# Reordering the work between the second convolution and the first scan tile in an eight-core convolution and selective-scan kernel

**Profile.** One profiled execution on the slowest core, in us unless ns is written; L12 is line 12 of the kernel. 1 busy time (PEld: TensorE's weight loads), 2 busy tenths in 40 slices (PEclk: granted clock), 3 DMA queues, 4 the chain that ended last, 5 costly groups with the idle time before them and its releaser, 6 DMA issues.

```text
span 1557.5 us, 35009 instructions; the slowest of 8 cores (1550.4 to 1557.5 us)
## 1 busy us (share of the span) xinstructions
PE 1490.5 (96%) x13956; PEld 1170.2 (75%) x13956; DVE 1194.3 (77%) x1923; ACT 761.8 (49%) x1344; POOL 639.5 (41%) x414
## 2 busy tenths in 40 slices
PE   8999999999999997889989999999999998999999
PEld 8999999999999994444445555555555554799999
DVE  6777777776555554899999999999999999533444
ACT  0000000334433415787868787788787885254322
POOL 0000000000000001789978889889899888300000
PEclk9999999999999999999999999999999999999999
DMA  6755555256222211798778878787778788000001
GB/s 189 239 199 190 196 177 187 86 127 163 83 94 93 84 45 55 197 233 210 208 178 222 223 191 203 200 225 202 209 196 223 184 234 223 3 4 5 4 34 58
DMA packets 123347, 236.59 MB, mean 152 GB/s; under 512 B 26544, under 2 KB 109872, under 8 KB 123184
## 3 DMA queue, kind: packets, MB, share of 16 engines
q1 hardware_dynamic: 118288, 207.73, 48.9%
q10 hardware_dynamic: 4896, 26.62, 4.3%
HBM read 190.95 MB, written 43.35 MB: 150 GB/s over the span
## 4 chain that ended last, share of the span: by engine, by line
PE 43%; DVE 18%; PEld 14%; issue 14%; ACT 8%; DMA 1%; POOL 1%; DVEq 0%; PEldq 0%; ACTq 0%; SPq 0%; POOLq 0%
PE ps L266 21%; PEld ps L266 14%; PE ps L930 14%; DVE ps L668 8%; DVE da L696 4%; PE ps L767 2%; DVE da L694 2%; ACT da L658 1%; PE ps L716 1%; DMA y_pairs<-yout 1%; PE ps L459 1%; ACT L1249 1%; ACT L1246 1%; PE ps L484 1%; PE ps L481 1%
## 5 line engine op out<-in xcount | busy, mean ns | idle before, releaser
L266 PE MATMUL ps<-xparts,signs 128*128 128x392 f32 x3072 | 568.4, 347 | 6.7 <-ACT signs L1174 3.7
L266 PEld LDWEIGHTS ps<-xparts,signs 128*128 128x128 f32 x3072 | 566.9, 189 | 8.4 <-ACT signs L1174 4.2
L705 POOL TENSOR_TENSOR room<-da,bsp 128x896 f32<-128x896 f32 x224 | 441.8, 1975 | 70.1 <-DVE da L694 51.6
L696 DVE TENSOR_TENSOR_SCAN da<-da,ps 128x449 f32<-128x449 f32 (+1 forms) x336 | 355.1, 1071 | 0.0
L1374 POOL MEMSET seld<- 128x2048 f32 x1 | 1.8, 1808 | 587.8 <-DVEq L177 587.8
L310 DVE BATCH_NORM_STATS2 stats<-ps 128x6 f32<-128x392 f32 x256 | 144.9, 567 | 103.1 <-PE ps L266 103.1
L658 ACT ACTIVATE da<-da,nega 128x448 f32<-128x448 f32 x336 | 211.0, 660 | 5.9 <-DMA da<-delta_copy 5.2
L668 DVE TENSOR_TENSOR ps<-ps,bsp 128x448 f32<-128x448 f32 x336 | 204.0, 607 | 8.9 <-PE ps L646 8.7
L645 PE MATMUL ps<-parts,seld 128*128 128x448 f32 x336 | 191.9, 571 | 13.5 <-DVE da L696 12.8
L950 DVE SCALAR_TENSOR_TENSOR pv<-ps,R 128x56 f32<-128x56 f32 (+1 forms) x394 | 95.4, 242 | 130.0 <-PE ps L930 126.7
L930 PE MATMUL ps<-pv,early 128*64 128x56 f32 x6600 | 193.7, 220 | 0.8 <-ACT pv L980 0.6
(11 more groups left out here) (136 smaller groups left out, 1567.1 us busy)
## 6 DMA issues: line engine op xcount, KB each, us to landing
da<-delta_copy SPq DMA_DIRECT2D x336, 224.0 KB, 5.4
xpad<-in_x_pairs SPq DMA_DIRECT2D x31, 841.0 KB, 5.7
dsp<-delta_copy SPq DMA_DIRECT2D x112, 224.0 KB, 5.1
da<-delta_u_copy SPq DMA_DIRECT2D x112, 224.0 KB, 5.2
y_pairs<-yout ACTq DMA_DIRECT2D x30, 784.0 KB, 5.6
yin<-y_pairs SPq DMA_DIRECT2D x30, 784.0 KB, 4.9
delta_copy<-dlt SPq DMA_DIRECT2D x28, 224.0 KB, 2.0
delta_u_copy<-dlt SPq DMA_DIRECT2D x28, 224.0 KB, 6.6
```

The costliest lines, as they stand in the source:

```text
L266: mm = pe.matmul(ps[:, b * QT + q, 0:QN], signs[:, layer, kx * 2 + ab, :], xparts[:, b, part, q * QR + ab:q * QR + ab + QR, kx:kx + W], st ...
L696: v.tensor_tensor_scan(a, a, d, start, ALU.mult, ALU.add).then_inc(S["scan_done"], 1)
L705: g.tensor_tensor(prod[:, j % 8:j % 8 + 2, :], elements(j, 2, n), bsp[:, n % 2, 1:2, :].to_broadcast([P, 2, T]), ALU.mult).then_inc(S["pro ...
```

**Starting point.**

| What | Before |
|---|---|
| Median time, us (lowest to highest) | 1559.36 (1558.06 to 1560.82) |
| Profiled execution, us | 1559.31 |
| Span of the profiled core, us | 1557.5 |
| Spans of the eight cores, us | 1550.4 to 1557.5 |
| TensorE busy | 96% |
| VectorE busy | 77% |
| ScalarE busy | 49% |
| GpSimd busy | 41% |
| Mean DMA rate, GB/s | 152 |

**Computes.**

```python
def _mamba(x, in_proj_w, conv_w, conv_b, x_proj_w, dt_proj_w, dt_proj_b, A_log, D, out_proj_w):
    xz = jnp.einsum('gld,ed->gle', x, in_proj_w)
    xi, z = jnp.split(xz, 2, axis=-1)
    xc = jax.lax.conv_general_dilated(...)              # 4 taps along the sequence
    u = jax.nn.silu(xc.transpose(0, 2, 1) + conv_b)
    dt, Bm, Cm = jnp.split(jnp.einsum('gld,ed->gle', u, x_proj_w), ...)
    delta = jax.nn.softplus(jnp.einsum('glr,dr->gld', dt, dt_proj_w) + dt_proj_b)
    A = -jnp.exp(A_log)
    def step(h, inputs):
        d_t, u_t, B_t, C_t = inputs
        dA = jnp.exp(d_t[..., None] * A)                # the decays
        h = h * dA + (d_t * u_t)[..., None] * B_t[:, None, :]
        y = jnp.einsum('gdn,gn->gd', h, C_t)
        return (h, y)
    ...
    y = (ys.transpose(1, 0, 2) + u * D) * jax.nn.silu(z)
    return jnp.einsum('gld,ed->gle', y, out_proj_w)

x = _L0_conv_ref(...)   # conv, batch norm, ReLU, conv, batch norm, residual, ReLU
x = _L1_conv_ref(...)   # channel layer norm, then x + mamba(x)
x = _L2_conv_ref(...)   # grouped convolutions, which the kernel folds into one
x = _L3_conv_ref(...)   # recurrences over rows and columns, four directions
```

**Modification.**

- The preamble's order of tasks: the second layer norm's first half (lnc 1) goes ahead of u of tile 0, the z tasks go after the B and C rows, and lnv 1 and dt 1 come last, behind the first three spreads of delta times u.
- Softplus of tiles 0 and 1 no longer sums its two parts on TensorE (the task "over"); VectorE adds them from SBUF (log_direct).
- For tile 0, VectorE instead of GpSimd does ln_scale, delta_sum and delta_times_u, and it does mix_bias before them. ScalarE does the ReLU of tile 0 after the logarithm.
- For tile 1, ln_shift, dt, the logarithm, delta, delta times u, its split in a high and a low part and the stores move into the units 0 to 9 of tile 0 (tables ACT_FIRST, DVE_FIRST, POOL_FIRST, SP_FIRST). The other tiles keep their tables.
- The dummy matmuls after the second barrier write another PSUM bank, and 12 instead of 30 are issued behind lnv 0.

```diff
-WARM_A, WARM_B, WARM_C = 14, 20, 30
+WARM_A, WARM_B, WARM_C = 14, 20, 12
...
+ACT_FIRST = {0: ["shift_first"], 1: ["dt_first"], 2: ["log_first"], 8: ["high"]}
+DVE_FIRST = {3: ["log_first"], 8: ["low"]}
+POOL_FIRST = {5: ["delta_first"], 7: ["delta_u"]}
+SP_FIRST = {5: ["ln_load"], 9: ["copy", "copy_u"]}
+
+def at(table, first, left_out, tile, j):
+    names = list(table.get(j, ()))
+    if tile:
+        return names
+    return list(first.get(j, ())) + [n for n in names if n not in left_out]
...
-        AHEAD = [("lnc", 0), ("lnv", 0), ("u", 0), ("dt", 0), ("bc0", 0), ("bc1", 0), ("over", 0), ("z", 0), ("u", 1), ("z", 1),
-                 ("lnc", 1), ("lnv", 1), ("dt", 1), ("over", 1)]
+        AHEAD = [("lnc", 0), ("lnv", 0), ("lnc", 1), ("u", 0), ("dt", 0), ("u", 1), ("bc0", 0), ("bc1", 0), ("z", 0), ("z", 1),
+                 ("lnv", 1), ("dt", 1)]
...
+        def relu_after(a):
+            a.activation(drelu[:, :], tmp_bank(("dt", 0)), ACT.Relu, bias=vec_c(3)).then_inc(S["d_relu"], 1)
+
+        def log_direct(v, n):
+            v.wait_ge(S["d_ln"], n + 1)
+            v.wait_ge(S["d_less"], n + 1)
+            since(v, "delta", n)
+            v.tensor_tensor(ds1[:, :], dln[:, :], dw[:, :], ALU.add).then_inc(S["d_over"], 1)
+            v.wait_ge(S["d_over"], n + 1)
+            v.scalar_tensor_tensor(ds1[:, :], ds1[:, :], 0.0, dexp[:, :], ALU.min, ALU.add).then_inc(S["d_log"], 1)
...
# TensorE
+                if (name, n) == ("z", 1):
+                    ...
+                    for j in range(LEAD["du"]):
+                        spread_du(pe, 0, j)
...
# ScalarE
-            a.preload_act_table_set("silu_and_others")
             ln_shift(a, 0)
+            act_task(a, "lnc", 1)
+            a.preload_act_table_set("silu_and_others")
             act_task(a, "u", 0)
             a.preload_act_table_set("natural_log_exp_and_others")
             act_task(a, "dt", 0)
             log_one_plus(a, 0)
+            relu_after(a)
+            a.preload_act_table_set("silu_and_others")
+            act_task(a, "u", 1)
+            high_part(a, 0)
             for name in BC:
                 act_task(a, name, 0)
-            a.preload_act_table_set("silu_and_others")
             act_task(a, "z", 0)
-            high_part(a, 0)
-            act_task(a, "u", 1)
             act_task(a, "z", 1)
             a.preload_act_table_set("natural_log_exp_and_others")
-            act_task(a, "lnc", 1)
+            for j in range(LEAD["decay"]):
+                decay(a, 0, j)
             act_task(a, "lnv", 1)
-            decay(a, 0, 0)
-            act_task(a, "dt", 1)
-            log_one_plus(a, 1)
-            for j in range(1, LEAD["decay"]):
-                decay(a, 0, j)
-            ln_shift(a, 1)
...
# VectorE
+            ln_scale(v, 0)
             mix_place(v)
-
             v.wait_ge(S["mixed"], 1)
-            log_sum(v, 0)
+            mix_bias(v)
             v.memset(ps[:, DU_BANK:DU_BANK + 4, 1:2], 0.0)
             v.memset(ps[:, DU_BANK:DU_BANK + 4, T + 2:T + 3], 0.0).then_inc(S["cleared"], 1)
+            ln_sum(v, 2)
+            log_direct(v, 0)
+            v.wait_ge(S["d_relu"], 1)
+            delta_sum(v, 0)
+            delta_times_u(v, 0)
             low_part(v, 0)
-            mix_bias(v)
-            ln_sum(v, 2)
             for j in range(LEAD["drive"]):
                 drive(v, 0, j)
-            log_sum(v, 1)
...
# GpSimd
-            ln_scale(g, 0)
-            delta_sum(g, 0)
-            delta_times_u(g, 0)
             ln_scale(g, 1)
-            delta_sum(g, 1)
```

More of the change, by code:

```diff
@@ L191, in build @@
             "prep", "cleared", "wdt_mm", "ready", "zeroed", "x_summed", "x_relu", "centred", "squared", "var_copied", "rstd", "scaled",
-            "xn_ready", "tmp_done", "u_ready", "sz_ready", "d_abs", "d_relu", "d_exp", "d_ln", "d_w", "d_less", "d_log",
+            "xn_ready", "tmp_done", "u_ready", "sz_ready", "d_abs", "d_relu", "d_exp", "d_ln", "d_w", "d_less", "d_over", "d_log",
             "delta", "delta_u", "high", "split", "dlt_stored", "du_stored", "pool_driven", "bc_ready", "du_spread", "exp_done",
@@ L502, in act_task @@
                 a.activation(dabs[:, :], src, ACT.Abs, bias=vec_c(3)).then_inc(S["d_abs"], 1)
-                a.activation(drelu[:, :], src, ACT.Relu, bias=vec_c(3)).then_inc(S["d_relu"], 1)
+                if n:
+                    a.activation(drelu[:, :], src, ACT.Relu, bias=vec_c(3)).then_inc(S["d_relu"], 1)
                 a.wait_ge(S["d_abs"], n + 1)
@@ L1054, in _ @@
                         load_du(sp, n, i)
-                    for name in SP_AT.get(j, ()):
+                    for name in at(SP_AT, SP_FIRST, ("copy", "copy_u", "ln_load"), tile, j):
                         if name == "ln_load":
@@ L1100, in _ @@
             barrier(pe, 2)
-            keep_warm(pe, 0, 12)
+            keep_warm(pe, 4, 12)
             for name, n in AHEAD:
@@ L1111, in _ @@
                 if (name, n) == ("lnc", 0):
-                    keep_warm(pe, 0, 12)
+                    keep_warm(pe, 4, 12)
                 if (name, n) == ("lnv", 0):
[L1114 to L1121, removed]
+                    keep_warm(pe, 4, WARM_C)
+                if (name, n) == ("z", 1):
+                    pe.wait_ge(S["zeroed"], 1)
+                    pe.wait_ge(S["mixed"], 1)
+                    pe.wait_ge(down_in, 16)
+                    pe.wait_ge(S["bias_step"], 1)
+                    for j in range(LEAD["du"]):
+                        spread_du(pe, 0, j)
             for tile in range(TILES):
@@ L1215, in _ @@
             ln_relu(a, 1)
+            ln_shift(a, 0)
+            act_task(a, "lnc", 1)
             a.preload_act_table_set("silu_and_others")
-            ln_shift(a, 0)
             act_task(a, "u", 0)
@@ L1242, in _ @@
                         decay(a, n, i)
-                    for name in ACT_AT.get(j, ()):
+                    for name in at(ACT_AT, ACT_FIRST, ("high",), tile, j):
                         if name == "silu":
@@ L1249, in _ @@
                                 a.preload_act_table_set("natural_log_exp_and_others")
+                        elif name == "shift_first":
+                            ln_shift(a, 1)
+                        elif name == "dt_first":
+                            act_task(a, "dt", 1)
+                        elif name == "log_first":
+                            log_one_plus(a, 1)
                         elif name == "high":
@@ L1336, in _ @@
                     scan(v, tile, j)
-                    for name in DVE_AT.get(j, ()):
-                        if name == "gate":
+                    for name in at(DVE_AT, DVE_FIRST, ("low",), tile, j):
+                        if name == "log_first":
+                            log_direct(v, 1)
+                        elif name == "gate":
                             if tile:
@@ L1391, in _ @@
                         times_c(g, tile, j - 1)
-                    for name in POOL_AT.get(j, ()):
-                        if name == "delta_u":
+                    for name in at(POOL_AT, POOL_FIRST, ("delta_u",), tile, j):
+                        if name == "delta_first":
+                            delta_sum(g, 1)
+                        elif name == "delta_u":
                             if tile + 1 < TILES:
```

**Estimate beforehand.** A chain of small dependent steps on all engines bounds the kernel until the first scan, VectorE afterwards. 12.6 us gained minus 6.0 in tile 0 leaves 6.6 us, giving 1552.8 us, range 1548.0 to 1557.5.

**Effect.** Run time stayed within half a per cent, down by 0.21%.

The changed kernel takes 1556.82 us, against 1559.55 us for the kernel before in the same set of runs (22 runs of each, medians). The ratio is 0.9979, with a 95% interval of 0.9970 to 0.9988: the change saves 3.3 us, with 1.9 to 4.7 us as its interval. The forecast was 6.6 us. A few executions of both kernels, up to 1672.5 us, ran with one die at a lower clock; the table's medians have them in, while every ratio and the medians under "Experiments" leave them out, and on that scale the changed kernel takes 1555.90 us.

A forecast was written before the change was run, and what follows sets the result against it.

The forecast's parts named there:

- The gain at the first scan: Before tile 0: delta stored 4.8 us earlier, no wait for tile 1's softplus; first scan near 617.6 us, 12.6 us gained.
- What tile 0 gives back: In tile 0: 1.2 us for log_direct, about 2.5 in units 0 to 3, about 2.3 at unit 8; 6.0 us lost.
- The two operations with which VectorE sums softplus of tile 1 (log_direct): In tile 0 on VectorE: log_direct of tile 1 costs 1.2 us.
- Units 0 to 3: In tile 0: ScalarE fits layer norm, dt and logarithm between decays, VectorE waits at unit 3; about 2.5 us lost.
- the wait for ScalarE's logarithm that the prediction had named: At unit 3 of tile 0: VectorE waits for ScalarE's work between decays, within the 2.5 us of units 0 to 3.
- Unit 8: In tile 0: low part waits for a 2.1 us product, delta times u of 1.1 us and the high part; about 2.3 us.
- Later tiles keep the gain: Behind tile 0: the 6.6 us gained is kept, since the order of the later tiles is unchanged.
- The way to the other side: In tile 0: VectorE, ScalarE and GpSimd wait in a ring, losing 17 us, giving 1563.5 us; chance of slower 0.04.

The follow-up runs named there:

- the first four experiments: Changed kernel with: tile 1's tasks before the first scan, 1551.55 us; softplus sum on TensorE, 1556.10; low part in unit 11, 1556.95; later TensorE taps, 1555.49.

**Why the prediction had the right sign and twice the gain.**

The main cause of the outcome: the first scan came 13.0 us earlier (mean of the eight cores), and tile 0 gave 11.7 us of it back, growing from 21.9 to 33.5 us between its first and its last scan. Of these, 5.0 us stand before scan 3, as the inputs of the next units had not come forward as far as the first scan: TensorE's taps ahead of the spread for unit 4 came 8.0 us earlier than before and GpSimd's product for unit 3 came 7.2 us earlier (means of the eight cores). Most of the rest are waits and slow operations of tile 1's tasks, which had made room for the early scan by moving into tile 0: 3.1 us where softplus of tile 1 stands (scans 3 to 4), and 3.3 us net in scans 4 to 9, where the low part now stands. Of 13.0 us, 1.3 us was left at the end of tile 0 and at the end of the last tile; the mean span fell by 2.0 us in the profiles and the timed kernel by 3.3 us (interval 1.9 to 4.7).

That the order inside tile 0 costs more than the early scan brings is shown by the run with the new order for tile 0 kept and tile 1's tasks put back ahead of the first scan. Its first scan came 6.4 us later than with the whole change, tile 0 took 22.1 us, and the kernel took 9.5 us less than the kernel before (interval 6.4 to 12.6). That run also gave the inputs of unit 3 the time that the whole change doesn't, so it shows the sum of the two causes and does not divide it.

- **The gain at the first scan.** Forecast 12.6 us, from an earlier store of delta and from the softplus of tile 1 leaving the preamble; measured 13.0 us. The sum was right, in part by luck, as its terms missed both ways. Means of the eight cores: the store of delta came 3.9 us earlier, not 4.8; the time from the store to the first decay was taken over unchanged and fell by 2.2 us (7.7 to 5.5); from that decay to the end of the first scan 6.9 us were won, and 7.8 were forecast. Before, ScalarE reached the first decay only behind the layer norm of tile 1, and after, the decay goes ahead of it.
- **What tile 0 gives back.** Forecast 6.0 us, measured 11.7 us. This is the term that was mis-sized, and it makes the whole miss: 12.6 - 6.0 = 6.6 us was forecast, and 13.0 - 11.7 = 1.3 us reached the end of the tile. Its parts follow.
- **The two operations with which VectorE sums softplus of tile 1 (log_direct).** They were priced at 0.6 us each, from VectorE alone. They read two operands from SBUF while GpSimd ran a product over SBUF, and took 1.44 and 2.38 us on the slowest core, 0.60 to 0.62 and 2.38 to 2.40 us on the seven others; scans 3 to 4 grew by 3.1 us against 1.2 us forecast. With GpSimd's products by C of these units cut to 32 columns they took 0.60 and 0.63 us.
- **Units 0 to 3.** Forecast 2.5 us, for ScalarE's logarithm. Measured 5.0 us, with other causes: TensorE's taps for tile 2, which stand ahead of the spread for unit 4 and wait for the layer norm of tile 1, and the store and load of delta times u for unit 3. On the slowest core the load ended the wait 0.3 us after the taps; on the seven others the taps came last, and GpSimd's product had ended 0.4 to 1.9 us before. TensorE's granted clock had fallen to 0.50 after that wait, so the four passes of the taps took 3.31 us, where four took 1.75 us at a clock of 0.95 in the kernel before. With the taps put later VectorE waited 3.7 us for GpSimd's product instead, and the kernel gained nothing over the whole change (4.5 us under the kernel before, interval 0.8 to 8.4). Only with the store and load put earlier too did scans 0 to 3 fall from 9.0 to 5.4 us, and then the wait for ScalarE's logarithm that the prediction had named appeared, with 2.6 us, and scans 3 to 4 grew from 4.6 to 6.3 us.
- **Unit 8.** Forecast 2.3 us; the wait was 3.1 us and the low part itself 0.94 us, as GpSimd's product started 0.8 us late behind its add for delta. With the low part three units later the wait went (scans 8 to 9: 1.5 us), but scans 9 to 15 grew by 4.0 us and the kernel gained nothing (2.8 us under the kernel before, interval -1.2 to 6.9): ScalarE and TensorE were held by the same chain.
- **Later tiles keep the gain.** This was right: 1.3 us at the end of tile 0, 1.3 us at the end of tile 27.
- **The way to the other side** was a ring of waits of VectorE, ScalarE and GpSimd in tile 0 that loses 17 us. By the prediction's own terms that gives 1559.4 - 12.6 + 17 = 1563.8 us, not the 1563.5 us that it states. Waits of these engines for each other are there, such as the low part's for ScalarE and ScalarE's for GpSimd, but a closed ring isn't shown, and all losses together were 11.7 us.

No repair inside tile 0 (the softplus sum of tile 1 on TensorE, a later low part, later taps, later taps with the earlier load, shorter products) moved the end by more than the runs can tell: the kernels took 2.8 to 4.8 us less than the kernel before, with intervals that all overlap that of the whole change. Only taking tile 1's tasks out of tile 0 moved it clearly.

The profiles' scans show 1.3 us and the ratio 3.3 us, as each profile is one execution and the time is that of the slowest core. In the 17 executions that the ratio counts, the eight spans of the changed kernel average 1551.7 us and the slowest of them 1554.7 us; in 29 executions of the kernel before, timed beside the first four experiments, they are 1554.5 and 1558.7 us. So the mean core gained about 2.8 us, and the slowest core stands 3.0 us over the mean instead of 4.2 us. Why the cores stand closer together is not shown.

**What to carry to other kernels.**

Work moved out of a preamble into a stage that one engine already fills was not hidden here: each moved task needs slack on every engine that it passes through, in the order in which that engine runs. Price it from rows with the same neighbours, above all for two-operand SBUF operations of VectorE beside GpSimd, and list every operand of the first few units with its own store, load and order, not only the one that was last before. When a start came 13 us earlier here, the second and third latest inputs became the limit, and taking away one wait at a time brought no gain that the runs could tell.

**What the runs showed of the hardware.**

- VectorE and GpSimd slow each other on SBUF. The same add of two SBUF operands (128x448, fp32) took 0.62 us with GpSimd idle and 1.44 us beside a product of GpSimd; a scalar_tensor_tensor with two SBUF operands took 0.62 and 2.38 us. The latter ran from 626.64 to 629.02 us; the product by C beside it ended at 628.54 us, and GpSimd's next product, by B, started at 628.50 us and took 1.51 us instead of 1.14. Which of the two was slowed went by which had started first: on the seven other cores the add started before the product (by 0.2 us) and took 0.60 to 0.62 us, while the product took 2.31 to 2.34 us instead of 2.10. The multiply by B on VectorE, with one of its operands in PSUM, took 0.60 to 0.63 us throughout. The Trainium skill, page "SBUF — State Buffer", section "Who interferes with whom", says that a VectorE instruction with two SBUF inputs contends with a GpSimd instruction that reads SBUF, and that one with at most one SBUF input, outside the two-port performance modes, doesn't. By that rule the two operations of log_direct contend with GpSimd's products and the multiply by B does not; this case's traces agree, with the numbers above.
- Two stores of the same size took different times to land: delta's, alone, had landed after 2.0 us (609.05 to the first load at 611.00), that of delta times u, behind two loads, after 4.0 us.
- TensorE fell to half its clock after a wait. On the slowest core it had no matmul from 615.3 to 619.4 us. From 619.4 us the granted clock was 0.50, the lower of its two levels (1.2 GHz), and it was back at the upper one (2.4 GHz) from 623.0 us on; over 619.4 to 624.0 us that is 0.65 on the mean. Two passes of a tap took 1.69 us at the lower level and 0.91 us at the upper one. The seven other cores show the same: 3.8 to 5.4 us without a matmul ahead of these taps, and 3.32 to 3.33 us for their first four passes (busy time by stretch: stretch, its length, PE, PEld, DVE, ACT, POOL, PEclk, DMA share, GB/s):

```profile
616.00:619.40 3.40, 0.00 (x0) 0.00 (x0) 2.89 (x4) 2.69 (x6) 1.13 (x1) 0.97 1.11 178
619.40:624.00 4.60, 4.56 (x10) 2.54 (x11) 0.63 (x1) 4.57 (x9) 1.08 (x1) 0.65 0.92 231
```
